# Retrieval of a fused state-space, memory and MLP layer: moved from after the loop over the batches into its steps, one hop a step

### What is the reference?

```python
y = _mamba2(_rmsnorm(x, norm_w), ...)                       # x is layernormed
scores = sigmoid((relu(y @ scorer_w1.T) @ scorer_w2.T)[..., 0])
pool, prio, counts = _update_memory(y, scores, summ_w, ...) # best <= 50 tokens with score > 0.5
retrieve_mask = (mean(scores, axis=1) > TAU2) & (counts > 0)
k, v, q = pool @ k_w.T, pool @ v_w.T, y @ q_w.T
logits = where(memory_mask, einsum('btd,bpd->btp', q, k) * scale, -1e9)
attn = softmax(logits, axis=-1)
retrieved = einsum('btp,bpd->btd', attn, v)
gate = sigmoid(concatenate([y, retrieved], axis=-1) @ gate_w.T)
y = y + gate * retrieved * retrieve_mask
s = residual + y                                            # residual: layernormed x
g = _silu(_L0_ffn_ref(xn, ...))                             # 256 -> 512 -> 512 -> 128
out = x + s * g
```

### What was edited?

`logits`, `soft_exp`, `attention_T` and what belongs to them are called in each step for the batch three back, `retrieve`, `gate_tanh`, `retrieved`, `final` and the store for the batch four back; the choice stays at two back. Only the last four batches are blended in `last_step`. In the loop the logits and the transposed attention share bank 4 with the scores, the retrieval shares bank 1 with the second half of the MLP, the scorer's hidden layer moves to bank 7; new waits guard these. `layer1` of the second half and the scorer move to other places in the queues, and GpSimd's sums are grouped anew (three operations in `base_sum` and three in `final`, before five and two). The diff, with the reordered `last_step` and some of the rest cut:

```diff
...
-LAG = 2
+PICK, ATTEND, BLEND = 2, 3, 4
...
-        def pH(b):
-
-            return (pX if b == NB - 1 else pG)[0:HID, 0:T]
-
         def pW(r):
 
-            return (pA, pG, pB)[r % 3]
+            return {NB - 3: pA, NB - 1: pB}.get(r, pG)
 
         def pR(r):
 
-            return (pY, bank[1], bank[7], bank[0])[r % 4]
+            return {NB - 3: bank[0], NB - 2: pY}.get(r, bank[1])
...
                 if has(b, 1):
                     relayout(b + 1)
+                if has(b, -BLEND):
+                    store(b - BLEND)
 
             steps(step, step)
-            for r in range(NB):
+            for r in range(NB - BLEND, NB):
...
-                if has(b, -2):
-                    pe.wait_ge(S["h_ready"], b - 1)
-                elif has(b, -1):
+                if has(b, -1):
                     pe.wait_ge(S["mix_ready"], 3 * b)
+                if has(b, -1 - ATTEND):
+                    pe.wait_ge(S["atT_ready"], b - ATTEND)
...
-                pe.wait_ge(S["mix_ready"], 3 * b + (6 if has(b, 1) else 3))
-                if not has(b, 1):
-                    pe.wait_ge(S["m_ready"], b)
-                    pe.wait_ge(S["vv_ready"], b)
-                mm(pH(b), sw1T[:, :], yTall[:, b, :], start=True, stop=True).then_inc(S["h_done"], 1)
+                mm(bank[7][0:HID, T:2 * T], sw1T[:, :], yTall[:, b, :], start=True, stop=True).then_inc(S["h_done"], 1)
...
+                    if has(b, -BLEND):
+                        pe.wait_ge(S["fin0_ready"], b - BLEND + 1)
...
                 else:
-                    pe.wait_ge(S["atT_ready"], r - 2)
+                    pe.wait_ge(S["mix_ready"], 3 * (r + ATTEND) + 3)
...
                 else:
-                    pe.wait_ge(S["fin0_ready"], r - 3)
+                    pe.wait_ge(S["h2_hi_ready"], 2 * (r + BLEND))
+                    pe.wait_ge(S["h2_lo_ready"], 2 * (r + BLEND))
...
                 x_by_token(b)
                 layer1(b, par, 0)
-                layer1(b, par, 1)
                 if has(b, -1):
                     gated_T(b - 1)
                 norm_T(b + 1)
+                if has(b, -BLEND):
+                    retrieve(b - BLEND)
                 if has(b, -1):
                     out_proj(b - 1)
                 scores(b)
@@ -637,25 +630,30 @@
                 if has(b, -1):
                     y_T(b - 1)
                 conv_proj(b + 1, 1 - par, 0)
-                if has(r, 0):
-                    key_T(r)
+                layer1(b, par, 1)
+                if has(b, -PICK):
+                    key_T(b - PICK)
                 conv_proj(b + 1, 1 - par, 1)
                 segment(b, 1)
                 layer2(b, 0, (0,))
+                if has(b, -1):
+                    scorer(b - 1)
                 segment(b, 2)
                 layer2(b, 0, (1,))
-                if has(r, 0):
-                    gather(r)
+                if has(b, -PICK):
+                    gather(b - PICK)
                 layer2(b, 1, (0,))
                 layer2(b, 1, (1,))
                 z_proj(b + 1, 1 - par)
                 cum(b + 1)
-                if has(r, 0):
-                    pool_vectors(r)
-                if has(b, -1):
-                    scorer(b - 1)
+                if has(b, -ATTEND):
+                    logits(b - ATTEND)
+                if has(b, -PICK):
+                    pool_vectors(b - PICK)
                 layer3(b)
                 recur(b)
+                if has(b, -ATTEND):
+                    attention_T(b - ATTEND)
                 if has(b, -1):
                     scorer_row(b - 1)
...
                 x_by_token(b)
                 gated_T(b - 1)
+                layer1(b, par, 0)
                 scores(b)
...
+                logits(b - 3)
+                layer2(b, 0, (1,))
...
                 out_proj(b)
+                attention_T(b - 3)
                 layer2(b, 1, (1,))
-                attention_T(0)
...
-                logits(10)
-                attention_T(9)
-                retrieve(8)
+                attention_T(b - 1)
                 pool_vectors(b)
-                for i in range(9, NB):
-                    if has(i, 2):
-                        logits(i + 2)
-                    if has(i, 1):
-                        attention_T(i + 1)
-                    retrieve(i)
+                logits(b)
+                retrieve(b - 1)
+                attention_T(b)
+                retrieve(b)
...
                 x_out(b)
                 if has(b, -1):
                     squares(b - 1)
+                hidden_high(b, 0, 0)
+                if has(b, -1):
                     gated_T_out(b - 1)
-                hidden_high(b, 0, 0)
                 xT_high(b + 1, 1 - par)
+                if has(b, -PICK):
+                    mean_score(b - PICK)
+                if has(b, -BLEND):
+                    gate_tanh(b - BLEND)
                 if has(b, -1):
                     y_out(b - 1)
-                if has(r, 0):
-                    mean_score(r)
-                hidden_high(b, 0, 1)
                 exp_dt(b + 1)
                 decay_exp(b, 0)
+                if has(b, -1):
+                    y_T_out(b - 1)
                 conv_start(b + 1, 0)
+                hidden_high(b, 0, 1)
                 conv_start(b + 1, 1)
                 decay_exp(b, 1)
+                if has(b, -1):
+                    scorer_out(b - 1)
+                decay_exp(b, 2)
                 hidden_high(b, 1, 0)
-                if has(r, 0):
-                    chosen_out(r)
-                decay_exp(b, 2)
-                if has(b, -1):
-                    y_T_out(b - 1)
+                if has(b, -PICK):
+                    chosen_out(b - PICK)
                 hidden_high(b, 1, 1)
                 conv_tanh(b + 1, 0)
+                z_tanh(b + 1)
                 cum_out(b + 1)
-                if has(r, 0):
-                    vectors_out(r)
-                z_tanh(b + 1)
-                if has(b, -1):
-                    scorer_out(b - 1)
+                if has(b, -PICK):
+                    vectors_out(b - PICK)
+                if has(b, -ATTEND):
+                    soft_exp(b - ATTEND)
                 mlp_tanh(b)
                 conv_tanh(b + 1, 1)
+                if has(b, -ATTEND):
+                    attention_out(b - ATTEND)
...
-                r = b - LAG
-                if has(r, 0):
-                    keys(r)
+                if has(b, -PICK):
+                    keys(b - PICK)
                 hidden_low(b, 0, 0)
                 xT_low(b + 1, 1 - par)
                 if has(b, 2):
                     stats(b + 2, par, half + 1)
                 dt_raw(b + 1)
+                if has(b, -BLEND):
+                    retrieved(b - BLEND)
                 if has(b, 2):
...
                 mixing(b, 0)
                 hidden_low(b, 0, 1)
-                if has(r, 0):
-                    choose(r)
+                if has(b, -PICK):
+                    choose(b - PICK)
                 conv(b + 1, 0)
-                hidden_low(b, 1, 0)
                 mixing(b, 1)
                 mixing(b, 2)
+                hidden_low(b, 1, 0)
                 hidden_low(b, 1, 1)
                 conv(b + 1, 1)
                 conv_silu(b + 1, 0)
+                if has(b, -ATTEND):
+                    least(b - ATTEND)
                 mlp_out(b)
+                if has(b, -ATTEND):
+                    attention(b - ATTEND)
                 gated(b)
                 z_gate(b + 1)
...
-                o, u = base[:, r % 2, :, :], yall[:, r, :, :]
+                o = base[:, r % 2, :, :]
                 if r >= 2:
-                    pool.wait_ge(S["u_kept"], r - 1)
+                    pool.wait_ge(S["fin_step"], 2 * (r - 2) + 1)
                 for j in range(TJ):
                     g.tensor_scalar(o[:, j, :], xall[:, r, j, :], norms[:, 0, r, j:j + 1], norms[:, 1, r, j:j + 1],
                                     ALU.mult, ALU.add).then_inc(S["base_step"], 1)
-                pool.wait_ge(S["base_step"], 4 * r + 2)
-                pool.wait_ge(S["s_done"], r + 1)
-                pool.wait_ge(S["yT_done"], 2 * r + 2)
+                pool.wait_ge(S["base_step"], TJ * (r + 1))
                 pool.wait_ge(S["y_ready"], 2 * r + 2)
-                g.tensor_tensor(o, o, u, ALU.add).then_inc(S["base_step"], 1)
-                pool.wait_ge(S["base_step"], 4 * r + 3)
-                pool.wait_ge(S["g_ready"], 2 * r + 2)
-                g.tensor_tensor(o, o, gall[:, r, :, :], ALU.mult).then_inc(S["base_step"], 1)
-                pool.wait_ge(S["base_step"], 4 * r + 4)
-                g.tensor_tensor(u, o, xall[:, r, :, :], ALU.add).then_inc(S["u_kept"], 1)
+                g.tensor_tensor(o, o, yall[:, r, :, :], ALU.add).then_inc(S["base_ready"], 1)
 
             def final(r):
 
-                pool.wait_ge(S["u_kept"], r + 1)
-                pool.wait_ge(S["fin0_ready"], r + 1)
                 o = fin[:, r % 2, :, :]
```

(189 more changed lines are left out.)

### Where does the old version spend its time?

One profiled execution on the slowest core, in us unless ns is written; L12 is line 12 of the kernel. 1 busy time (PEld: TensorE's weight loads), 2 busy tenths in 40 slices (PEclk: granted clock), 3 DMA queues, 4 the chain that ended last, 5 costly groups with the idle time before them and its releaser, 6 DMA issues. The chain is left out here.

```text
span 484.2 us, 9112 instructions
## 1 busy us (share of the span) xinstructions
PE 418.4 (86%) x2744; PEld 302.6 (62%) x2744; DVE 317.8 (66%) x868; ACT 237.3 (49%) x659; POOL 321.9 (66%) x839
## 2 busy tenths in 40 slices
PE   2389899996999698997999699969988889999995
PEld 1256676774667575766677466747665665776673
DVE  4768888886888788896888688868864331231111
ACT  2226666654665565575565466645753423222221
POOL 5876887788868787978778886878762322322523
PEclk9999999998899998999899889989987965555555
DMA  5000000000000000000000000000000000000011
GB/s 135 14 2 13 13 1 14 13 2 13 1 13 1 14 2 12 3 13 6 8 14 2 13 1 2 1 4 1 2 2 0 2 12 12 22 22 23 22 33 32
DMA packets 14616, 6.24 MB, mean 13 GB/s; under 512 B 4036, under 2 KB 14568, under 8 KB 14568
## 3 DMA queue, kind: packets, MB, share of 16 engines
q1 hardware_dynamic: 12648, 5.64, 4.1%
q10 hardware_dynamic: 1920, 0.02, 0.2%
HBM read 3.36 MB, written 2.10 MB: 11 GB/s over the span
## 5 line engine op out<-in xcount | busy, mean ns | idle before, releaser
L1093 DVE SCALAR_TENSOR_TENSOR acc<-bank,cw,acc 128x253 f32<-128x253 f32 (+2 forms) x192 | 77.5, 473 | 0.0
L523 PE MATMUL bank<-h_hi,k 128*128 128x256 f16 x256 | 61.4, 281 | 1.1 <-DVE h_lo L1114 0.9
L524 PE MATMUL bank<-h_lo,k 128*128 128x256 f16 x256 | 61.3, 281 | 0.0
L800 ACT ACTIVATE h_hi<-bank 128x512 f16<-128x512 f32 x64 | 38.2, 597 | 37.4 <-PE bank L524 36.7
L1114 DVE SCALAR_TENSOR_TENSOR h_lo<-bank,h_hi 128x512 f16<-128x512 f32 x64 | 43.8, 684 | 16.7 <-ACT h_hi L800 16.7
L1452 POOL TENSOR_TENSOR fin<-fin,gall 128x256 f32<-128x256 f32 x16 | 11.6, 724 | 61.8 <-issue 50.1
L1175 DVE TENSOR_REDUCE mn<-bank 128x2 f32<-128x100 f32 x16 | 4.2, 261 | 52.8 <-PE bank L577 52.8
L1122 DVE TENSOR_TENSOR mix<-decay,bank 128x512 f32<-128x512 f32 x48 | 31.3, 679 | 9.8 <-ACT decay L806 9.8
L771 ACT ACTIVATE acc<-bank,cb_sb,cw 128x256 f32<-128x256 f32 x64 | 32.1, 561 | 10.6 <-PE bank L396 10.4
L442 PE MATMUL bank<-seg_r,seg_l 15*128 15x512 bf16 x48 | 20.2, 420 | 18.7 <-DMA seg_l<-parts 16.1
L806 ACT ACTIVATE decay<-bank 128x512 f32<-128x512 f32 x48 | 28.8, 600 | 9.2 <-PE bank L444 9.0
(11 more groups left out here) (232 smaller groups left out, 1280.4 us busy)
## 6 DMA issues: line engine op xcount, KB each, us to landing
xall<-in_L_attn_x SPq DMA_DIRECT2D x16, 128.0 KB, 2.2
out<-obuf SPq DMA_DIRECT2D x16, 128.0 KB, 1.8
seg_r<-parts SPq DMA_DIRECT2D x48, 2.0 KB
inw_ld<-in_L_attn_in_w SPq DMA_DIRECT2D x1, 384.0 KB
k_ld<-in_L_ffn_k SPq DMA_DIRECT2D x1, 256.0 KB, 3.1
seg_l<-parts SPq DMA_DIRECT2D x16, 6.0 KB
outw_ld<-in_L_attn_out_w SPq DMA_DIRECT2D x1, 128.0 KB, 4.3
gatew_ld<-in_L_attn_gate_w SPq DMA_DIRECT2D x1, 128.0 KB, 3.6
```

The costliest lines, as they stand in the source:

```text
L523: mm(o, k1_16[:, k, m * P:(m + 1) * P], h1_hi[:, k, :], start=k == 0, stop=False)
L524: last = mm(o, k1_16[:, k, m * P:(m + 1) * P], h1_lo[:, k, :], start=False, stop=k == FB - 1)
L800: go(dst[:, 2 * half:2 * half + 2, :], F[half][:, :].rearrange("p (c t) -> p c t", c=2), ACT.Relu).then_inc(S[ready], 1)
L1093: v.scalar_tensor_tensor(acc[:, c, late:], src[:, i * T:(i + 1) * T - late], cw[:, c, k:k + 1], acc[:, c, late:], ALU.mult, ALU.add).then_ ...
```

### What were the times without the change?

| what | value |
|---|---|
| median of three executions | 485.04 us |
| the profiled execution: its time, and the span of its trace | 485.95 us, 484.2 us |
| TensorE (PE) busy | 418.4 us, 86% |
| GpSimd (POOL) busy | 321.9 us, 66% |
| VectorE (DVE) busy | 317.8 us, 66% |
| ScalarE (ACT) busy | 237.3 us, 49% |
| PE, DVE, ACT, POOL busy from 305 to 355 us (50 us of the loop) | 44.8, 40.8, 30.5, 41.3 us |
| granted TensorE clock, mean of the span | 0.868 of full speed |

### What was predicted before the run?

TensorE was taken to set the pace in the loop and, at half clock, after it. 351 us to the last running sum, 34 us for moved work and 58 us of end gave 443 us of span, 445 us of time, range 428 to 463.

### Did it help?

The kernel now needs 7.8% less time.

| kernel | median, us | runs | from |
|---|---|---|---|
| before | 485.37 | 4 | 482.56 to 488.87 |
| changed | 447.63 | 4 | 446.94 to 449.0 |

The ratio is 0.9223, with a 95% interval of 0.9158 to 0.9288: faster by 7.8%, 37.7 us.

What follows compares the result with a forecast made beforehand.

Steps and rivals of the forecast that it cites:

- the mechanism: Retrieval after the loop holds TensorE at half clock, 5.5 us a batch; in the loop, full clock takes about half.
- The loop's term: In the loop: moved matmuls at full clock add some 2.8 us in each of twelve steps, 34 us.
- The end's term: From the last running sum to the end: 133 us before, 58 us after the change.
- 5, 20 and 30 us: After the last running sum: rest of step 14, last step up to its recurrence, then one batch's chain of small hops.
- the 18.7 us for which the segment matmuls waited: In the loop: idle time waiting for copied rows, about 1.1 us a step, which new hops would meet.
- 4 us or more: In each step: free time of VectorE, ScalarE and GpSimd, which get 1 to 2 us more work.
- some tenths: In the loop: cost per step of new hops (attention's transpose behind softmax, banks 1 and 4 passed on), meeting idle time.
- with its two or three predecessors' retrievals in its gaps: At the end: earlier batches' retrievals fit into gaps of one batch's chain, about 30 us in all.
- The other side: In the loop: in-order queues meet waits late, each step grows 7 us, about 494 us; slower by over 1%: 0.06.

### Why was the prediction right, point by point?

**The result.** 445 us was forecast within 428 to 463, and 447.6 us was measured. The direction and the mechanism hold. That the sum came within 3 us is partly luck: its term for the loop was 8 us too high, its term for the end 11 us too low, and the two errors cancel. Three smaller readings were off and change nothing: the parts of the end's term (5, 20 and 30 us) add up to 55 us and not to the 58 us that the sum used; of the 18.7 us for which the segment matmuls waited, 16.1 us were for the copied rows; and GpSimd had 3.8 us a step free, not "4 us or more".

**The cause, shown.** The kernel became 37.7 us faster because the retrieval of most batches no longer runs after the loop, where it had TensorE to itself at half clock, 5.5 us a batch. The stretch from the last running sum to the end shrank from 133.8 to 69.0 us, by 64.8 us, and eleven of the sixteen batches' retrievals have left it (516 matmuls became 305, 19 a batch), which at 5.49 us each are 60.4 us. In the loop the same work runs almost throughout at full clock (0.97 on the mean), and the loop grew by only 26.1 us. Three runs bear on it. With the new order of the loop's calls but the retrieval left after it the kernel took 491.95 us against 484.18, slower. Without any retrieval the changed kernel's loop took 323.3 us, against 323.6 us for the kernel before with its retrieval after the loop: taken whole, the new loop is not faster in itself. And twelve useless matmuls per batch in the tail of the kernel before raised the granted clock there from 0.5 to 1.0, brought a batch from 5.49 to 4.37 us, and made the kernel 14 us faster (470.33 against 484.18 us).

**How much of it is the clock.** At full clock the retrieval of a batch took 2.96 us of TensorE in that run, against 5.5 us. An estimate from these rows: the eleven batches at full clock in their old place would have saved 11 x 2.53 = 28 us, if the clock could be had for nothing. The changed kernel saved 39 us, so the larger part is the clock. Of the other 11 us some 6 are idle time of the loop that the retrieval now fills (eleven times 2.96 us are 32.6 us, and the loop without its retrieval is only 26.3 us shorter), and some 4 are what the last stretch shrank beyond the 60.4 us. That split is worked out, not run.

**The loop's term: 34 us forecast, 26.1 us measured.** The prediction put 2.8 us on each of twelve steps and let the idle time pay only for the hops. Per batch TensorE needs 2.96 us at full clock, so the size of the work was right, even a little low. Two things made the term too large. Only eleven retrievals lie before the last running sum, 31 us at the prediction's own price. And the steps that hold them absorb some of the work: they grew by 21.4 us against the kernel before, 1.9 us each (by 27.6 us, 2.5 us each, against the changed kernel without retrieval, whose order makes these steps shorter). The other 4.7 us lie in the first four steps, which hold no retrieval and for which nothing was put down. Most of the eleven take 23.97 us with retrieval and 22.03 us without, 1.94 us more; two take 26.8 and 27.0 us, and in them the clock falls to half for a while. TensorE's waits in the last eleven steps were 15.8 us for the copied rows and 9.2 us for the normalised input before; in the changed kernel neither is among them, and these are (engine, line, releaser: total us, times, longest):

```profile
PE bank L578 <- DVE at L1158: 13.9, 11, 1.4
PE bank L519 <- DVE h_lo L1088: 7.6, 11, 0.7
PE bank L464 <- ACT xtok L786: 3.3, 10, 0.3
```

So the idle time was traded for another. The hop that the prediction had called "some tenths" is the first row: the transpose of the attention waits 1.3 us a step for the softmax on VectorE, which sits behind the MLP's output in that engine's queue. In these eleven steps the changed kernel has a mean granted clock of 0.97 against 0.95 before, with two stretches of half clock in 269 us; without its retrieval it has 1.00.

**The end's term: 58 us forecast, 69.0 us measured.** The last recurrence ended 23 us after the last running sum, as forecast (25 us). From there to the end 30 us were put down and 45.7 us were measured. The step that was wrong is "with its two or three predecessors' retrievals in its gaps". Without the retrieval the stretch from the last running sum to the end is 50.6 us, so the retrievals of the last five batches add 18.4 us to it. Some 7 us of them are the last batch's own logits, attention and retrieval, which the prediction had counted; the predecessors' are the rest and did not vanish in gaps. TensorE's work for them is on the path, and the granted clock is at half again for nearly all of the time from 412 us on (0.52). From the chain of work that ended last in the changed kernel (start, duration, what):

```profile
413.48 1.09 PE bank L578 x4
...
419.52 2.00 PE bank L595 x4
421.52 1.15 PE bank L597 x4
...
427.47 1.02 PE bank L578 x4
...
431.87 2.00 PE bank L595 x4
433.88 1.15 PE bank L597 x4
435.03 1.04 PE bank L578 x4
436.09 0.39 ACT atT L848
436.52 2.07 PE bank L595 x4
438.59 1.16 PE bank L597 x4
439.78 0.39 ACT gate L854
440.19 0.43 DVE fin L1165
```

The rows up to 433.88 are transposes and retrievals (L578, L595 and L597) of the two batches before the last. With the chain's other rows of logits and transposes, which are not shown, the three batches before the last hold 11 us of it, as much as the term was short; that is an estimate, added up from the chain's rows. The attention and retrieval of the last batch follow from 435.03 us. The last batch's retrieval alone takes 3.2 us there (2.07 and 1.16 us), where at full clock it took 1.8 us (1.13 and 0.71).

**The other side.** That in-order queues would make each step a chain and add 7 us was given a small chance. It did not come: the last eleven steps grew by 1.9 us each. The order of the calls has a price, though: alone it made the kernel 8 us slower (1.8%). In the profiled execution the loop's part of it, 4.3 us, lies in the first four steps (80.5 us against 75.9). That part was not in the prediction, and which of the moved calls costs it was not tried.

**Left open.** In the kernel before, from the fourth step on, steps of 20.0 to 20.6 us mostly alternate with steps of 22.8 to 26.1 us, and the loop's short stretches of half clock fall into the long ones, as the waits for the copied rows seem to do. Whether the waits bring the clock down was not tried. That the changed kernel's loop has fewer such stretches may be part of why it grew so little.

### What carries over to other kernels?

A stage in which TensorE is 99% busy is not at its limit if the granted clock beside it is 0.5: read the two lines together, and price work that moves between stages at the clock of the stage it moves to. Here the retrieval's fp32 matmuls, left to the end, ran at half clock and cost nearly twice as much (5.49 us a batch against 2.96); mixed into the loop they were had almost throughout at full clock, and even useless fp16 matmuls beside them paid for themselves. For what is left to the end count the last batches' work in full: here some 11 us of the batches before the last did not disappear in the gaps of the last one's chain.

### What was not expected of the hardware?

Adding 192 matmuls made the kernel 14 us faster. In the kernel before, the granted clock fell to 0.5 (1.2 GHz) at about 391 us, right after a thin stretch (TensorE was busy for 0.5 of the 2 us from 388 to 390). Then it stayed there to TensorE's last matmul at 479 us, although TensorE waited at most 0.7 us at a time, and from 392 to 476 us it was busy for 83.25 of 84 us. With twelve fp16 matmuls of 256 columns more per batch the clock also fell at that point (0.50 from 394 to 396 us), but it was back at 1.00 (2.4 GHz) from 398 us to the end, and the steady part from 404 to 464 us has the same share of busy time. Only this one amount was run, so how little would do is open.

The Trainium skill ("TensorE: Matmul & The Clock Gate", section "HAM oscillation — how this bites in real kernels") asks for no long idle gaps of TensorE, if the clock is to stay up. This case's trace shows that gaps are not the whole of it. In the 11 us before the fall at 391 us TensorE's longest wait was 1.8 us, and after it the clock stood at half to TensorE's last matmul, 88 us, with no wait over 0.7 us.
